# First biases added in PSUM, the middle norm by halves, turned products ahead of the main ones, and the seventh expert summed by GpSimd

## Chip, cores and metric

The kernel runs on the eight cores of one Trainium2 chip. Each core works on one batch element of 256 tokens with 128 channels; all weights are read by every core. The metric is the device time of the slowest core in microseconds (us), the median of several executions.

## What is computed

The reference, cut to what matters. `_layernorm` is the plain one without gains, `_silu` is x times its sigmoid.

```python
mod = (_silu(c) @ wmod).reshape(c.shape[0], 6, 1, -1)
sa, ca, ga, sb, cb, gb = (mod[:, i] for i in range(6))
ga = (2 * (ga >= 0) - 1) * jnp.maximum(jnp.abs(ga), 0.25)      # gb likewise
h = _layernorm(x, axis=-1) * (1 + ca) + sa
x = x + ga * attn(h)            # 12 layers, 16 heads of 8
h = _layernorm(x, axis=-1) * (1 + cb) + sb
x = x + gb * ffn(h)

# attn, a layer (no softmax):
qkv = x @ Wqkv[i].T + bqkv[i]
att = einsum('bhqd,bhkd->bhqk', q, k) * scale
x = einsum('bhqk,bhkd->bhqd', att, v) @ Wproj[i].T + bproj[i] + x

# ffn: softmax over 8 experts, the two best kept and divided by their sum (comb)
for e in range(8):
    a, b = split(h @ W1[e].T + b1[e])
    out = out + ((a * sigmoid(b)) @ Wo.T + bo) * comb[..., e:e + 1]
```

## The kernel before

It is one function with a hand-written stream of instructions for each engine; the order on each engine is the order of the code, and semaphores are the only links between engines. Nothing is scheduled by a planner.

**Head.** SP's queue loads x and then the layers' weights in order (`load_layer`, L172), with the broadcast biases of k and v (`load_biases`, L175) between them. VectorE takes mean and variance of the two token tiles, POOL the root, and VectorE and ScalarE form the normalized tiles `w` (with 1 added). Since attention has no softmax, tokens are needed only through their Gram matrix: TensorE forms the column sums (`ones_g_bank`, two products) and the Gram matrix (`gram`, L350, two products). From these VectorE makes `u0_t` (`u_t` in the profile) by way of `u0_shift`. Every layer then works on 128x128 matrices `t` and `u` only. The biases of k and v of layers 0 and 1 arrive as one row; TensorE spreads it over all partitions by a product with ones (`rows_bank`, L358), ScalarE copies it to `bkv_sb` (L625), and VectorE adds it to layer 0's k (`copy_k`, L775) and gv (L858).

**Layers.** Layer l multiplies k by gv (m), makes q, gq, s, gs, and the next layer's k and gv, for which the product of two layers' weights is formed ahead (`weights_ahead`, L376, 128x256; layer 0 needs the weights of layers 1 and 2). POOL prepares bias tiles (`bias_tiles`, L242).

**Middle.** The attention result of tile t goes to two banks, `attn_act[t]` and `attn_dve[t]` (L502 to L505): ScalarE squares and sums the first (L694) and takes one root for both tiles (L697), VectorE copies the second to `xc1`, takes the reciprocal (L920) and scales a diagonal (`rstd_diag`), by which TensorE turns and scales the tile (`turned_z`). From it VectorE makes `h_hi` (rounded), ScalarE `h_t`, VectorE the rest `h_lo`. POOL makes `x1` from `xc1` (L313).

**Experts.** A unit n is one of 7 experts times one of 2 token tiles. Its bias is written to one of 6 PSUM slots, by TensorE or, for `BY_ACT = (6, 7, 9, 11, 13)`, by ScalarE once the gate of the slot's last user is done (L717 to L722); three products add `h_hi` and `h_lo` parts; ScalarE takes the sigmoid, VectorE multiplies by it and by the expert's share `kept` (`gate`, L946) into `gm`; POOL adds `gm` up into `acc`, expert 1 to 5 (L316). The logits (L541), the two best and the shares (the routing, L958 to L985) are small VectorE steps, each behind the one before.

**Tail.** The eighth expert is computed turned (`turned_part`, `gm_turned`, `turned_product`). `gather` (L563) turns `acc` and expert 6's `gm` into the same bank, ScalarE copies it to `acc_t`, the main products follow, and VectorE builds the output from `x1_bo` (L1008), the main part (`base`, L1021) and the turned part (L1026). SP stores tile 0, ScalarE's queue tile 1.

## Time and profile before

| | before |
|---|---|
| median of 3 executions | 72.01 us (71.91 to 72.07) |
| profiled execution | 71.9 us, span of its slowest core 70.1 us |
| spans of the eight cores | 69.5 to 70.1 us |
| TensorE busy | 65.4 us (93%) |
| VectorE, ScalarE, POOL busy | 42.2, 38.5, 42.1 us |
| moved by DMA | 9.46 MB, mean 135 GB/s |

The profile is one execution, its span runs from the first to the last instruction of a core. PE is TensorE, PEld its weight loads, DVE VectorE, ACT ScalarE, POOL GpSimd, SP the engine that issues most loads. A float32 product takes two passes, which the profile records as two entries each. L with a number is a line of the kernel; the products all have the line of the helper `mm`, so they are told apart by their tiles.

### The profile page before, as it was taken

How to read it: one execution, taken by the hardware profiler on the slowest of the kernel's cores; microseconds unless marked ns; L12 is line 12 of the kernel's file. 1: busy time of each engine (PE TensorE's matmuls, PEld its weight loads, DVE VectorE, ACT ScalarE, POOL GpSimd, SP SyncE). 2: the span in 40 equal slices, each digit the busy share in tenths (PEclk: the TensorE clock that was granted, in tenths of full speed). 3: DMA queues.
4: the chain of work that ended last, by engine and by line, in shares of the span. 5: the costliest groups of instructions: out<-in, count | busy, mean ns of one | idle time of the engine just before them, and what ended most of it. 6: DMA issues, size and time to landing. Idle time of an engine off the chain costs nothing.

```text
span 70.1 us, 1482 instructions; the slowest of 8 cores (69.5 to 70.1 us)
## 1 busy us (share of the span) xinstructions
PE 65.4 (93%) x457; PEld 58.9 (84%) x457; DVE 42.2 (60%) x162; ACT 38.5 (55%) x120; POOL 42.1 (60%) x77
## 2 busy tenths in 40 slices
PE   4996989999999999999999999999999999999950
PEld 4985779999999999999999999889658768889940
DVE  0046185545472828685766858772757999777570
ACT  0654244255344264868685944774982796777400
POOL 6308146057969274999999998398330049995000
PEclk9999999999999999999999999999999999999998
DMA  0889999899999999899730000000000000000002
GB/s 0 178 151 245 255 281 258 234 334 341 375 165 297 299 304 323 270 315 309 276 87 6 0 0 0 0 9 0 0 0 5 0 0 0 0 0 0 9 0 75
DMA packets 5258, 9.46 MB, mean 135 GB/s; under 512 B 1393, under 2 KB 2545, under 8 KB 4994
## 3 DMA queue, kind: packets, MB, share of 16 engines
q1 hardware_dynamic: 4816, 9.15, 46.0%
q10 hardware_dynamic: 434, 0.21, 1.1%
q8 instruction: 4, 0.07, 0.5%
q14 instruction: 4, 0.03, 0.1%
HBM read 9.23 MB, written 0.13 MB: 134 GB/s over the span
## 4 chain that ended last, share of the span: by engine, by line
PE 85%; DMA 5%; DVE 3%; issue 1%; POOL 1%; DVEq 1%; POOLq 0%
PE bank L328 83%; DMA x_sb<-x 5%; PE bank L331 2%; POOL rstd L227 1%; DVE stats L741 1%; DVE u_t L768 1%; DVE u_shift L764 1%; DVEq L45 0%; DVE w L753 0%; DVE base L1021 0%; DVE mean_var L744 0%; DVE var_eps L746 0%; DVE out_sb L1026 0%; DVEq L763 0%; POOLq L230 0%
## 5 line engine op out<-in xcount | busy, mean ns | idle before, releaser
L777 DVE SCALAR_TENSOR_TENSOR k<-bkv_sb,bank 128x128 f32<-128x128 f32 x12 | 3.4, 286 | 10.1 <-PE bank L328 10.1
L254 POOL TENSOR_SCALAR gq_bias<-ones_g,bq_left 128x128 f32<-128x128 f32 x9 | 5.4, 601 | 6.6 <-ACT bq_left_mean L646 6.6
L250 POOL TENSOR_SCALAR gv_bias<-bkv_sb,g_col 128x128 f32<-128x128 f32 x11 | 6.6, 603 | 3.0 <-ACT g_col L630 2.3
L659 ACT ACTIVATE s<-bank 128x128 f32<-128x128 f32 x12 | 3.3, 277 | 9.0 <-PE bank L328 8.9
L257 POOL TENSOR_SCALAR u_bias<-ones_g,beta 128x128 f32<-128x128 f32 x10 | 7.6, 760 | 0.0
L950 DVE SCALAR_TENSOR_TENSOR gm<-bank,kept,sig 128x256 f32<-128x256 f32 x14 | 6.4, 480 | 1.6 <-ACT sig L709 1.5
L328 PE MATMUL bank<-w_sb,tu 128*128 128x128 f32 x44 | 6.9, 275 | 0.0
L328 PE MATMUL bank<-w_sb 128*128 128x256 f32 x22 | 6.6, 381 | 0.0
L328 PE MATMUL bank<-tu,w_sb 128*128 128x128 f32 x42 | 6.5, 275 | 0.0
L709 ACT ACTIVATE sig<-bank 128x256 f32<-128x256 f32 x14 | 5.2, 378 | 2.3 <-PE bank L328 2.3
L328 PEld LDWEIGHTS bank<-w_sb,tu 128*128 128x128 f32 x44 | 6.0, 192 | 0.1
L638 ACT ACTIVATE w_ahead<-bank 128x256 f32<-128x256 f32 x11 | 4.2, 383 | 3.5 <-PE bank L328 3.5
L328 PE MATMUL bank<-w_hi,h_hi 128*128 128x512 f32 x14 | 5.7, 409 | 0.0
L328 PE MATMUL bank<-w_hi,h_lo 128*128 128x512 f32 x14 | 5.6, 402 | 0.0
L322 POOL TENSOR_TENSOR acc<-acc,gm 128x256 f32<-128x256 f32 x8 | 5.6, 733 | 0.0
L328 PEld LDWEIGHTS bank<-tu,w_sb 128*128 128x128 f32 x42 | 5.6, 192 | 0.0
L328 PE MATMUL bank<-gv,k 128*128 128x128 f32 x24 | 5.5, 312 | 0.0
L328 PE MATMUL bank<-w_lo,h_hi 128*128 128x512 f32 x14 | 5.6, 397 | 0.0
L328 PE MATMUL bank<-ones 128*128 128x128 f32 x20 | 4.4, 400 | 1.0 <-POOL ones L213 1.0
L873 DVE TENSOR_TENSOR m<-bank,head_mask 128x128 f32<-128x128 f32 x12 | 3.5, 292 | 2.9 <-PE bank L328 2.9
L284 POOL TENSOR_TENSOR w_lo<-w_sb,w_hi 128x512 fp32r<-128x512 f32 x4 | 5.1, 1270 | 0.0
L651 ACT ACTIVATE w_hi<-w_sb 128x512 fp32r<-128x512 f32 x8 | 5.0, 625 | 0.0
(199 smaller groups left out, 184.4 us busy)
## 6 DMA issues: line engine op xcount, KB each, us to landing
w_sb<-w_layer SPq DMA_DIRECT2D x11, 320.0 KB, 11.1
w_sb<-w_t SPq DMA_DIRECT2D x2, 1024.0 KB, 16.6
bkv_sb<-b_kv SPq DMA_DIRECT2D x2, 512.0 KB, 10.9
b_wide<-b_sel SPq DMA_DIRECT2D x1, 1024.0 KB, 12.8
bkv_sb<-b_kv SPq DMA_DIRECT2D x1, 256.0 KB, 8.4
wmod_sb<-wmod_rest SPq DMA_DIRECT2D x1, 256.0 KB, 18.5
w_sb<-w_layer SPq DMA_DIRECT2D x1, 192.0 KB, 4.6
c_mod_sb<-c_mod ACTq DMA_DIRECT2D x1, 128.5 KB, 3.3
```

Of the source, the lines that this page charges most:

```text
L250: nc.gpsimd.tensor_scalar(gv_bias[:, layer, :], bkv_sb[:, layer, SECOND], g_col[:], None, ALU.mult).then_inc(S["gv_bias_ready"], 1)
L254: nc.gpsimd.tensor_scalar(gq_bias[:, layer, :], ones_g[:], bq_left[:, layer:layer + 1], None, ALU.mult).then_inc(S["gq_bias_ready"], 1)
L257: nc.gpsimd.tensor_scalar(u_bias[:, layer, :], ones_g[:], beta[:, layer:layer + 1], None, ALU.mult).then_inc(S["u_bias_ready"], 1)
L284: nc.gpsimd.tensor_tensor(w1_lo[:, e, :], w1_sb[:, e, :], f32(w1_hi[:, e, :]), ALU.subtract).then_inc(S["low_by_pool"], 1)
L322: nc.gpsimd.tensor_tensor(acc[:, t], before, gm[:, e, t], ALU.add).then_inc(S["acc_step"], 1)
L328: return nc.tensor.matmul(dst, lhs_t, rhs, start=start, stop=stop, skip_group_check=True)
L638: nc.scalar.activation(w_ahead[:, layer % AHEAD, :], spare_bank[:, BOTH], ACT.Copy).then_inc(S["ahead_ready"], 1)
L651: nc.scalar.activation(w1_hi[:, e, :], w1_sb[:, e, :], ACT.Copy).then_inc(S["w1_rounded"], 1)
L709: nc.scalar.activation(sig[:, n % SLOTS, :], unit_slots[:, n % SLOTS, H:H1], ACT.Sigmoid).then_inc(S["sig_ready"], 1)
L777: nc.vector.scalar_tensor_tensor(out=k[:], in0=bkv_sb[:, layer, FIRST], scalar=1.0 / P, in1=k_bank[:, FIRST], op0=ALU.mult, op1=ALU.add).t ...
L873: nc.vector.tensor_tensor(m[:], m_bank[:, FIRST], head_mask[:], ALU.mult).then_inc(S["m_ready"], 1)
L950: nc.vector.scalar_tensor_tensor(out=gm[:, e, t, :], in0=unit_slots[:, n % SLOTS, 0:H], scalar=kept[:, t, e:e + 1], in1=sig[:, n % SLOTS, ...
```

## The change

- x is loaded so that partition p holds tokens 2p and 2p+1 (the stores likewise), in place of p and p+128.
- The bias row of layer 0 is added by products into the banks of k and gv: `plus_inv` (all 1/128) times the row for k, `ones_g` times the row for gv. VectorE copies both banks. The 128x512 product, its bank and ScalarE's copy are gone; layer 1's biases come as a broadcast load behind layer 2's weights, and layer 3's weights now stand ahead of the biases of layers 2 and 3.
- Both column sums stand ahead of both Gram products.
- In the middle, square, root, reciprocal and diagonal go tile by tile; the identity product for tile 1 moves in between the attention products; VectorE makes `h_t` as well; the first products of unit 1 stand ahead of the logits; POOL's `x1` waits for `h_lo`.
- The routing handles both tiles in one instruction at most steps.
- POOL adds experts 1 to 6. `gather` turns only `acc`, tile 0 as soon as its sum is done. The turned products stand ahead of the main ones, with `gather(1)` between their halves, and the output is built from the turned part first. `x1_bo` moves in between the gates of units 10 to 13.

```diff
-            sp.dma_start(x_sb[:], x.rearrange("(t p) c -> p t c", p=P)).then_inc(S["x_in"], 16)
+            sp.dma_start(x_sb[:], x.rearrange("(p t) c -> p t c", t=NT)).then_inc(S["x_in"], 16)
...
             load_layer(2)
+            load_biases(1, 2, "bkv_first_in")
+            load_layer(3)
             load_biases(2, 4, "bkv_second_in")
-            load_layer(3)
             load_biases(4, 8, "bkv_third_in")
...
+            nc.gpsimd.memset(plus_inv[:], 1.0 / P).then_inc(S["plus_inv_built"], 1)
...
-            pool.wait_ge(S["xc1_ready"], NT)
+            pool.wait_ge(S["h_lo_ready"], NT)
             for t in range(NT):
...
-            for e in range(1, TURNED - 1):
+            for e in range(1, TURNED):
...
             mm(ones_g_bank[:, FIRST], ones[:], w[:, 0, FIRST], stop=False)
-            gram(0)
-            pe.wait_ge(S["bkv_rows_in"], 16)
-            mm(rows_bank, ones[:], bkv_rows[:]).then_inc(S["rows_mm"], 1)
             pe.wait_ge(S["w1_ready"], 1)
             mm(ones_g_bank[:, FIRST], ones[:], w[:, 1, FIRST], start=False).then_inc(S["ones_g_mm"], 1)
+            gram(0)
             gram(1).then_inc(S["gram_mm"], 1)
...
-            mm(k_bank[:, FIRST], t0_t[:], w_sb[:, 0, WK]).then_inc(S["k_done"], 1)
+            mm(k_bank[:, FIRST], t0_t[:], w_sb[:, 0, WK], stop=False)
+            pe.wait_ge(S["plus_inv_built"], 1)
+            pe.wait_ge(S["bkv_rows_in"], 16)
+            mm(k_bank[:, FIRST], plus_inv[:], bkv_rows[:, FIRST], start=False).then_inc(S["k_done"], 1)
             mm(q_bank[:, FIRST], w_sb[:, 0, WQ], t0_t[:]).then_inc(S["q_done"], 1)
...
-            mm(gv_bank[:, FIRST], u0_t[:], w_sb[:, 0, WV]).then_inc(S["gv_done"], 1)
+            mm(gv_bank[:, FIRST], u0_t[:], w_sb[:, 0, WV], stop=False)
+            pe.wait_ge(S["ones_g_ready"], 1)
+            mm(gv_bank[:, FIRST], ones_g[:], bkv_rows[:, SECOND], start=False).then_inc(S["gv_done"], 1)
             mm(gq_bank[:, FIRST], w_sb[:, 0, WQ], u0_t[:]).then_inc(S["gq_done"], 1)
...
-            pe.wait_ge(S["bkv_first_ready"], 1)
...
-            residual(attn_dve[1], 1)
...
                 mm(attn_act[t][:, 0:WIDE], w_t[:, tokens(t)], a[:], start=False).then_inc(S["attn_done"], 1)
-            for t in range(NT):
+                if t == 1:
+                    residual(attn_dve[1], 1)
                 mm(attn_dve[t][:, 0:WIDE], w_t[:, tokens(t)], a[:], start=False).then_inc(S["attn_done"], 1)
...
             pe.wait_ge(S["h_hi_ready"], 1)
             hidden_high(0)
             pe.wait_ge(S["h_hi_ready"], 2)
+            hidden_high(1)
             pe.wait_ge(S["h_ready"], 2)
...
             pe.wait_ge(S["small_in"], 64)
             for t in range(NT):
             last.then_inc(S["logit_mm"], 1)
             pe.wait_ge(S["h_lo_ready"], 1)
             hidden_low(0)
-            hidden_high(1)
             pe.wait_ge(S["h_lo_ready"], 2)
             hidden_low(1)
...
             def gather(t):
+                pe.wait_ge(S["acc_step"], (TURNED - 2) * NT + t + 1)
                 for j in range(NJ):
-                    turn(acc_banks[:, t, tokens(j)], acc[:, t, tokens(j)], start=(j == 0), stop=False)
-                for j in range(NJ):
-                    last = turn(acc_banks[:, t, tokens(j)], gm[:, TURNED - 1, t, tokens(j)], start=False)
+                    last = turn(acc_banks[:, t, tokens(j)], acc[:, t, tokens(j)])
                 last.then_inc(S["acc_turned"], 1)
...
-            pe.wait_ge(S["acc_step"], (TURNED - 2) * NT)
-            for t in range(NT):
-                pe.wait_ge(S["gm_ready"], UNITS - 1 + t)
-                gather(t)
+            gather(0)
...
-            pe.wait_ge(S["gm_turned_ready"], 1)
-            for t in range(NT):
-                turned_product(0, t)
+            for j in range(NJ):
+                pe.wait_ge(S["gm_turned_ready"], j + 1)
+                for t in range(NT):
+                    last = turned_product(j, t)
+                if j == 0:
+                    gather(1)
+            last.then_inc(S["turned_mm"], 1)
             for t in range(NT):
                 pe.wait_ge(S["acc_t_ready"], t + 1)
...
-            pe.wait_ge(S["gm_turned_ready"], 2)
-            for t in range(NT):
-                turned_product(1, t).then_inc(S["turned_mm"], 1)
...
-            act.wait_ge(S["rows_mm"], 1)
-            nc.scalar.activation(bkv_sb[:, 0:2, :], rows_bank.rearrange("p (l c) -> p l c", l=2),
-                                 ACT.Copy).then_inc(S["bkv_first_ready"], 1)
...
-                act.wait_ge(S["attn_done"], t + 1)
+                act.wait_ge(S["attn_done"], 2 * t + 1)
...
-            act.wait_ge(S["squared"], NT)
-            nc.scalar.activation(std2[:], var2[:], ACT.Sqrt).then_inc(S["std2_done"], 1)
+                act.wait_ge(S["squared"], t + 1)
+                nc.scalar.activation(std2[:, t:t + 1], var2[:, t:t + 1], ACT.Sqrt).then_inc(S["std2_done"], 1)
...
-            act.wait_ge(S["one_cb_ready"], 1)
-            for t in range(NT):
-                act.wait_ge(S["h_hi_ready"], t + 1)
-                nc.scalar.activation(h_t[:, t * P:(t + 1) * P], turned_z[t], ACT.Identity, bias=mod[:, 0:1],
-                                     scale=one_cb[:]).then_inc(S["h_ready"], 1)
...
-            dve.wait_ge(S["bkv_first_ready"], 1)
-            copy_k(0)
+            dve.wait_ge(S["k_done"], 1)
+            nc.vector.tensor_copy(k[:], k_bank[:, FIRST]).then_inc(S["k_ready"], 1)
             dve.wait_ge(S["gv_done"], 1)
-            dve.wait_ge(S["g_col_ready"], 1)
-            nc.vector.scalar_tensor_tensor(out=gv[:], in0=bkv_sb[:, 0, SECOND], scalar=g_col[:], in1=gv_bank[:, FIRST],
-                                           op0=ALU.mult, op1=ALU.add).then_inc(S["gv_ready"], 1)
+            nc.vector.tensor_copy(gv[:], gv_bank[:, FIRST]).then_inc(S["gv_ready"], 1)
...
-                dve.wait_ge(S["attn_done"], NT + t + 1)
+                dve.wait_ge(S["attn_done"], 2 * t + 2)
                 nc.vector.tensor_copy(xc1[:, t, :], attn_dve[t][:, 0:WIDE]).then_inc(S["xc1_ready"], 1)
-            dve.wait_ge(S["std2_done"], 1)
-            nc.vector.reciprocal(rstd2[:], std2[:]).then_inc(S["rstd2_done"], 1)
-            dve.wait_ge(S["rstd2_done"], 1)
-            for t in range(NT):
+                dve.wait_ge(S["std2_done"], t + 1)
+                nc.vector.reciprocal(rstd2[:, t:t + 1], std2[:, t:t + 1]).then_inc(S["rstd2_done"], 1)
+                dve.wait_ge(S["rstd2_done"], t + 1)
...
-            for t in range(NT):
-                dve.wait_ge(S["h_hi_ready"], t + 1)
-                dve.wait_ge(S["h_ready"], t + 1)
+                nc.vector.tensor_scalar(h_t[:, t * P:(t + 1) * P], turned_z[t], one_cb[:], mod[:, 0:1], ALU.mult,
+                                        ALU.add).then_inc(S["h_ready"], 1)
+            dve.wait_ge(S["h_ready"], NT)
+            for t in range(NT):
...
-            for t in range(NT):
-                nc.vector.tensor_scalar(below[:, t, :], logits(t), largest[:, t, 0:1], None,
-                                        ALU.subtract).then_inc(S["below_ready"], 1)
+            nc.vector.tensor_tensor(below[:], both_logits, each(largest[:, :, 0:1]),
+                                    ALU.subtract).then_inc(S["below_ready"], 1)
+            noted(nc.vector.tensor_tensor(equal[:], both_logits, each(largest[:, :, 1:2]), ALU.is_equal))
+            noted(nc.vector.tensor_tensor(over[:], both_logits, each(largest[:, :, 1:2]), ALU.is_gt))
             dve.wait_ge(S["small_in"], 64)
-            for t in range(NT):
-                noted(nc.vector.tensor_scalar(over[:, t, :], logits(t), largest[:, t, 1:2], 2.0 * E, ALU.is_gt, ALU.mult))
-                noted(nc.vector.scalar_tensor_tensor(out=equal[:, t, :], in0=logits(t), scalar=largest[:, t, 1:2],
-                                                     in1=rank[:], op0=ALU.is_equal, op1=ALU.mult))
             after_noted()
-            noted(nc.vector.tensor_tensor(order[:], over[:], equal[:], ALU.add))
+            noted(nc.vector.tensor_tensor(equal[:], equal[:], each(rank[:].rearrange("p (o e) -> p o e", o=1)), ALU.mult))
+            after_noted()
+            noted(nc.vector.scalar_tensor_tensor(out=order[:], in0=over[:], scalar=2.0 * E, in1=equal[:], op0=ALU.mult,
+                                                 op1=ALU.add))
...
-            for t in range(NT):
-                noted(nc.vector.scalar_tensor_tensor(out=kept[:, t, :], in0=order[:, t, :], scalar=order_top[:, t, 1:2],
-                                                     in1=score[:, t, :], op0=ALU.is_ge, op1=ALU.mult))
+            noted(nc.vector.tensor_tensor(kept[:], order[:], each(order_top[:, :, 1:2]), ALU.is_ge))
+            after_noted()
+            noted(nc.vector.tensor_tensor(kept[:], kept[:], score[:], ALU.mult))
...
-            for n in range(SLOTS + 4, UNITS):
-                gate(n)
             after_noted()
             dve.wait_ge(S["wo_gain_ready"], 1)
             dve.wait_ge(S["x1_ready"], NT)
-            for t in range(NT):
-                nc.vector.scalar_tensor_tensor(out=x1_bo[:, t, :], in0=bo_gain[:], scalar=bo_share[:, t:t + 1],
-                                               in1=x1[:, t, :], op0=ALU.mult, op1=ALU.add).then_inc(S["x1_bo_ready"], 1)
+            for n in range(SLOTS + 4, UNITS):
+                gate(n)
+                if n >= UNITS - 4 and n % 2 == 0:
+                    t = (n - UNITS + 4) // 2
+                    nc.vector.scalar_tensor_tensor(out=x1_bo[:, t, :], in0=bo_gain[:], scalar=bo_share[:, t:t + 1],
+                                                   in1=x1[:, t, :], op0=ALU.mult, op1=ALU.add).then_inc(S["x1_bo_ready"], 1)
...
             dve.wait_ge(S["x1_bo_ready"], NT)
-            for t in range(NT):
+            dve.wait_ge(S["turned_mm"], 1)
+            for t in range(NT):
+                nc.vector.scalar_tensor_tensor(out=base[:, t, :], in0=turned_banks[:, t, FIRST],
+                                               scalar=turned_share[:, t:t + 1], in1=x1_bo[:, t, :], op0=ALU.mult,
+                                               op1=ALU.add).then_inc(S["base_ready"], 1)
+            for t in range(NT):
+                dve.wait_ge(S["base_ready"], t + 1)
                 dve.wait_ge(S["main_mm"], t + 1)
-                nc.vector.scalar_tensor_tensor(out=base[:, t, :], in0=main_banks[:, t, FIRST], scalar=inv[:, t:t + 1],
-                                               in1=x1_bo[:, t, :], op0=ALU.mult, op1=ALU.add).then_inc(S["base_ready"], 1)
-            for t in range(NT):
-                dve.wait_ge(S["base_ready"], t + 1)
-                dve.wait_ge(S["turned_mm"], t + 1)
-                nc.vector.scalar_tensor_tensor(out=out_sb[:, t, :], in0=turned_banks[:, t, FIRST],
-                                               scalar=turned_share[:, t:t + 1], in1=base[:, t, :], op0=ALU.mult,
-                                               op1=ALU.add).then_inc(S["out_ready"], 1)
+                nc.vector.scalar_tensor_tensor(out=out_sb[:, t, :], in0=main_banks[:, t, FIRST], scalar=inv[:, t:t + 1],
+                                               in1=base[:, t, :], op0=ALU.mult, op1=ALU.add).then_inc(S["out_ready"], 1)
```

On TensorE at the start, before; `w` are the normalized token tiles, `t_t` and `u_t` the layers' first matrices, `w_sb` the weights:

```order
L328 MATMUL bank<-w,ones 128x128
L328 MATMUL bank<-w 128x129
L328 MATMUL bank<-bkv_rows,ones 128x512
L328 MATMUL bank<-w,ones 128x128
L328 MATMUL bank<-w 128x129
L328 MATMUL bank<-w_sb,t_t 128x128
L328 MATMUL bank<-t_t,w_sb 128x128
L328 MATMUL bank<-w_sb,u_t 128x128
L328 MATMUL bank<-u_t,w_sb 128x128
```

The same place with the change:

```order
L330 MATMUL bank<-w,ones 128x128 x2
L330 MATMUL bank<-w 128x129 x2
L330 MATMUL bank<-w_sb,t_t 128x128
L330 MATMUL bank<-bkv_rows,plus_inv 128x128
L330 MATMUL bank<-t_t,w_sb 128x128
L330 MATMUL bank<-w_sb,u_t 128x128
L330 MATMUL bank<-bkv_rows,ones_g 128x128
L330 MATMUL bank<-u_t,w_sb 128x128
```

The 128x512 product is gone, the column sums stand together, and two 128x128 bias products stand behind the products for k and gv.

On VectorE at the end of the experts, before; `gm` are the gates, `x_bo` is x1_bo:

```order
L1000 TENSOR_TENSOR turned_share<-kept,inv 128x2
L950 SCALAR_TENSOR_TENSOR gm<-bank,kept,sig 128x256 x5
L1008 SCALAR_TENSOR_TENSOR x_bo<-bo_gain,bo_share,x 128x128 x2
L1015 SCALAR_TENSOR_TENSOR gm_turned<-bank,b_cols,sig_turned 128x256 x2
L1021 SCALAR_TENSOR_TENSOR base<-bank,inv,x_bo 128x128 x2
L1026 SCALAR_TENSOR_TENSOR out_sb<-bank,turned_share,base 128x128 x2
```

The same place with the change:

```order
L993 TENSOR_TENSOR turned_share<-kept,inv 128x2
L939 SCALAR_TENSOR_TENSOR gm<-bank,kept,sig 128x256 x2
L1002 SCALAR_TENSOR_TENSOR x_bo<-bo_gain,bo_share,x 128x128
L939 SCALAR_TENSOR_TENSOR gm<-bank,kept,sig 128x256 x2
L1002 SCALAR_TENSOR_TENSOR x_bo<-bo_gain,bo_share,x 128x128
L939 SCALAR_TENSOR_TENSOR gm<-bank,kept,sig 128x256
L1009 SCALAR_TENSOR_TENSOR gm_turned<-bank,b_cols,sig_turned 128x256 x2
L1015 SCALAR_TENSOR_TENSOR base<-bank,turned_share,x_bo 128x128 x2
L1021 SCALAR_TENSOR_TENSOR out_sb<-bank,inv,base 128x128 x2
```

The two x1_bo stand behind the gates of units 10 and 12, and base and output have exchanged their parts.

On TensorE at the very end, before; `acc` is POOL's sum, `acc_t` its turned copy:

```order
L331 MATMUL bank<-ident,acc 128x128 x2
L331 MATMUL bank<-ident,gm 128x128 x2
L331 MATMUL bank<-ident,acc 128x128 x2
L331 MATMUL bank<-ident,gm 128x128 x2
L328 MATMUL bank<-wo_gain,gm_turned 128x128 x2
L328 MATMUL bank<-wo_gain,acc_t 128x128 x4
L328 MATMUL bank<-wo_gain,gm_turned 128x128 x2
```

The same place with the change:

```order
L333 MATMUL bank<-ident,acc 128x128 x2
L330 MATMUL bank<-wo_gain,gm_turned 128x128 x2
L333 MATMUL bank<-ident,acc 128x128 x2
L330 MATMUL bank<-wo_gain,gm_turned 128x128 x2
L330 MATMUL bank<-wo_gain,acc_t 128x128 x4
```

Four transposes are gone, those of tile 1 stand between the turned products, and the main products come last.

## Rows read from the trace of the kernel before

**Rows 1.** The page's first line.

```profile
span 70.1 us, 1482 instructions; the slowest of 8 cores (69.5 to 70.1 us)
```

**Rows 2.** Busy time by stretch: length, PE, PEld, DVE, ACT, POOL, clock.

```profile
10.38:48.60 38.22, 38.19 (x310) 36.54 (x309) 24.00 (x94) 21.98 (x74) 29.40 (x48) 1.00 0.65 194
```

**Rows 3.** Timeline of the head, core 4: start, us, engine, line, operation.

```profile
6.70 0.46 PE L328 MATMUL bank<-w,ones 128*128 128x128 f32 x2 [0.70 <-DVE w L753]
...
7.22 1.02 PE L328 MATMUL bank<-bkv_rows,ones 128*128 128x512 f32 x2
...
8.08 0.39 PE L328 MATMUL bank<-w,ones 128*128 128x128 f32 x2
...
8.52 0.39 PE L328 MATMUL bank<-w_sb,t_t 128*128 128x128 f32 x2
8.57 0.35 DVE L764 TENSOR_SCALAR u_shift<-bank,shift 128x128 f32<-128x128 f32 x1 [1.62 <-PE bank L328]
...
8.96 0.35 DVE L768 SCALAR_TENSOR_TENSOR u_t<-bank,one_ca,u_shift 128x128 f32<-128x128 f32 x1
...
10.38 0.46 PE L328 MATMUL bank<-gv,k 128*128 128x128 f32 x2
```

**Rows 4.** DMA issues of the page: KB each, us from issue to landing.

```profile
bkv_sb<-b_kv SPq DMA_DIRECT2D x1, 256.0 KB, 8.4
...
c_mod_sb<-c_mod ACTq DMA_DIRECT2D x1, 128.5 KB, 3.3
x_sb<-x SPq DMA_DIRECT2D x1, 128.0 KB, 3.5
```

**Rows 5.** Timeline of the head, core 0.

```profile
2.23 0.91 SPq L173 DMA_DIRECT2D w_sb<-w_layer  x2
...
11.36 0.60 PE L328 MATMUL bank<-w_sb 128*128 128x256 f32 x2
```

**Rows 6.** DMA issues of core 0, second layer's weights.

```profile
w_sb<-w_layer SPq DMA_DIRECT2D x1, 320.0 KB, 8.4
```

**Rows 7.** DMA issues of core 7, second layer's weights.

```profile
w_sb<-w_layer SPq DMA_DIRECT2D x1, 320.0 KB, 8.2
```

**Rows 8.** Costliest groups of the page: busy us, mean ns, idle before.

```profile
L250 POOL TENSOR_SCALAR gv_bias<-bkv_sb,g_col 128x128 f32<-128x128 f32 x11 | 6.6, 603 | 3.0 <-ACT g_col L630 2.3
```

**Rows 9.** Timeline from the logits to unit 7, core 4.

```profile
52.66 0.58 PE L328 MATMUL bank<-wg_sb,h_t 128*128 128x8 f32 x4
...
53.28 0.25 DVE L960 MAX8 largest<-bank 128x8 f32<-128x8 f32 x2 [0.33 <-PE bank L328]
...
55.61 2.05 DVE L950 SCALAR_TENSOR_TENSOR gm<-bank,kept,sig 128x256 f32<-128x256 f32 x5
...
57.64 0.19 PEld L328 LDWEIGHTS bank<-w_hi,h_hi 128*128 128x128 f32 x1 [0.26 <-ACT bank L721]
```

**Rows 10.** Timelines of VectorE and POOL where both read SBUF, core 4.

```profile
34.04 0.71 DVE L805 TENSOR_TENSOR w_lo<-w_sb,w_hi 128x512 fp32r<-128x512 f32 x1
34.43 0.80 POOL L257 TENSOR_SCALAR u_bias<-ones_g,beta 128x128 f32<-128x128 f32 x1
...
60.39 0.15 DVE L999 TENSOR_TENSOR bo_share<-two,inv 128x2 f32<-128x2 f32 x1
60.46 0.75 DVE L1000 TENSOR_TENSOR turned_share<-kept,inv 128x2 f32<-128x2 f32 x1
```

**Rows 11.** Timeline of the tail, core 4.

```profile
58.36 5.61 POOL L322 TENSOR_TENSOR acc<-acc,gm 128x256 f32<-128x256 f32 x8
...
63.24 0.48 DVE L950 SCALAR_TENSOR_TENSOR gm<-bank,kept,sig 128x256 f32<-128x256 f32 x1 [0.35 <-ACT sig L709]
...
63.94 0.48 DVE L950 SCALAR_TENSOR_TENSOR gm<-bank,kept,sig 128x256 f32<-128x256 f32 x1 [0.21 <-ACT sig L709]
...
64.34 0.60 DVE L1008 SCALAR_TENSOR_TENSOR x_bo<-bo_gain,bo_share,x 128x128 f32<-128x128 f32 x2
...
67.46 0.61 DVE L1026 SCALAR_TENSOR_TENSOR out_sb<-bank,turned_share,base 128x128 f32<-128x128 f32 x2
```

31 lines of the change are left out of this document (17 added, 14 removed).

## Prediction, made before the changed kernel ran

> **What bounds the kernel now.** I read the page's head first, then the busy times by stretch, then the timeline of core 4 (the slowest) at the start, in the middle and at the end, and last the landing times of the first loads. Clock times below are core 4's unless a core is named. The eight spans lie between 69.5 and 70.1 us [rows 1]: what counts is the slowest. From 10.38 to 48.60 TensorE is busy for 38.19 of 38.22 us at full granted clock [rows 2]: the twelve layers are bound by TensorE's own stream. The change alters none of its instructions there, so an earlier start moves the whole loop as it is, if its loads are there. What can be won lies ahead of 10.38, between the loop and the experts' products, and behind these.
>
> **The head.** The first column sum is issued at 6.70, and the first layer's product k·gv at 10.38 [rows 3]. Between them TensorE turns the bias rows into a 128x512 product at 7.22, whose successor starts at 8.08: the queue is held for 0.86 us, and behind it stand the second column sum, the second Gram product, and VectorE's u_shift at 8.57 [rows 3].
>
> The change takes that product out and puts both column sums ahead of both Gram products. Products of 128 columns start 0.22 us apart (8.08 and 8.52 with one between) and are out 0.39 after their start [rows 3]. So the second column sum starts at 6.92 and is out at 7.31, and u_shift starts at 7.41 instead of 8.57. The Gram products start at 7.14 and 7.36 and are out at 7.75, so u_t starts at 7.85 instead of 8.96, 1.1 us earlier. k, its new bias product and q (7.58, 7.80, 8.02) fit in ahead of it. gv follows u_t by 0.4, at 8.25, and the new bias product behind it gives 0.22 back; gq and two identity products follow as now, and k·gv starts near 9.5: **0.9 us earlier**. VectorE doesn't bind: it copies gv at about 8.95 to 9.25. ScalarE loses the copy of the bias rows, which nothing on the path needs any more. POOL clears half as much, fills one more 128x128 tile, and then still waits for the variance: nothing.
>
> x arrives as 128 pieces of 1 KB instead of 256 of 512 B. The nearest row is c_mod, of the same size in 128 pieces, issued with it: 3.3 against 3.5 us [rows 4]. That bounds this edit between 0 and 0.2 us; I count 0, since the next wait would take it. The stores write the same pieces as now: nothing.
>
> What is late next is the second layer's weights, the second of the two loads whose issue begins at 2.23; it is issued at about 2.7. On core 0 the product that needs them (128x256) starts at 11.36 [rows 5], and they land 8.4 us after issue [rows 6], at 11.1. Core 0 is the earliest core (69.5). After the change it asks at 10.45 and waits until 11.2: it wins 0.2, to 69.3. Core 7's landed after 8.2 us [rows 7], at 10.9; cores with spans of 70.1 ask some 0.5 us later than core 0, at about 11.0 after the change, and win the 0.9, to 69.2. So the slowest core wins **0.8**; bounds 0.2 (a slow core with core 0's margin) and 1.1 (x and the weights 0.2 earlier).
>
> The bias broadcast of layer 1 is now a load of 128 KB in SP's queue behind those weights, in place of half of a load of 256 KB that landed 8.4 us after its issue at 3.2 [rows 4], 11.6; with half of it to go it lands between 10.6 and 11.5. POOL's two bias tiles (0.60 us each [rows 8]) end by 11.8 to 12.7, when VectorE asks for them at about 12.2 and 12.7. I count nothing; it costs 0.3 us if the load is that much later. The rest of SP's queue is put back by 128 KB, a quarter of the half megabyte behind it.
>
> **The middle.** By halves, the four attention products become tile 0, 0, 1, 1 with an identity product among them, so the last starts 0.22 later, and the first root, reciprocal and diagonal come sooner by as much. But TensorE issues four bias products ahead of the first turned tile either way, and the second tile's diagonal comes no sooner. VectorE then makes h_hi and h for both tiles alone, four steps one behind another, where ScalarE shared them. I find the end of h, and so the logits, where they are now, at 52.66 [rows 9]. The second tile's first two products move ahead of the logits and fill 0.46 us of idle TensorE; but unit 7 waits for a bias that ScalarE writes after the first gates (TensorE's load idles 0.26 us at 57.64 for it [rows 9]), so that time is only waited out there. The routing sets all that follows: 2.33 us from the first maximum at 53.28 to the first gate at 55.61 [rows 9]. Of its 13 small instructions two go, while a step is added to the chain: 0.2 less in all.
>
> Against that, POOL's x1 (two instructions of 0.6 us) moves from beside the diagonals to behind h_lo, beside the routing. Its price is not in the trace; two rows bound it. VectorE's turned_share, 128x2 from two SBUF tiles, took 0.75 us from 60.46 on, through a whole POOL addition (0.70), where bo_share, of the same shape, took 0.15 just before [rows 10]. On the other side w_lo, 128x512 from two SBUF tiles, began at 34.04 inside a POOL instruction of x1's kind (a tile times a column) and ended at 34.75, 0.3 behind the end of that one, where the next starts at 34.43 [rows 10]. 512 elements don't fit into 0.3 us, which x1_bo takes for 128 [rows 11], so w_lo cannot have waited for the end. The rank product meets x1's second instruction: 0 by w_lo, 0.4 by turned_share. x1 is of the kind that w_lo met, but the routing has four such steps, so I take 0.1. Middle: **-0.1**, bounds -0.25 and +0.2.
>
> The Trainium skill (SBUF — State Buffer, Who interferes with whom) says that a VectorE instruction with two SBUF inputs contends with a GpSimd instruction that reads SBUF, and that the later of the two is blocked for the whole of the other. By that rule the rank product waits out x1, the middle costs 0.2 and the time would be 71.4. By that rule turned_share is explained and w_lo is not: it did not wait for the end of its neighbour.
>
> **The tail.** POOL adds at 0.70 apiece without a gap up to 63.98 [rows 11], so two more additions would end at 65.4. Undisturbed, then: transposes of tile 0 at 64.8, turned products at 65.1, transposes of tile 1 at 65.5 (0.22), turned products (0.44), main products (0.88) until 67.1, the second output done at 67.6 against 68.07 [rows 11]: -0.47. Four transposes go, and the turned products no longer come last.
>
> But x1_bo, also from two SBUF tiles, moves from 64.34, where POOL had ended, in between the gates, where POOL adds [rows 11]. Here turned_share is the nearer row: the same kind of neighbour. The first x1_bo, behind gate 10, costs nothing if it waits 0.5 us, since gate 12 waits for ScalarE at 63.24. But it puts the additions back by its 0.30. The second asks at 63.72, behind gate 12; the running addition, put back, ends at 64.25; x1_bo runs to 64.55, and gate 13 moves from 63.94 to 64.5 [rows 11]. The twelfth addition then starts at 65.25 and ends at 65.95. From its end TensorE needs 0.1 + 0.22 + 0.44 + 0.88 and 0.2 to come out, and VectorE 0.4: 68.2. If POOL is put back by 0.20 each time, as u_bias was beside w_lo (0.80 [rows 10], where bias tiles take 0.60), 68.0. I take **0**, bounds -0.47 and +0.15.
>
> **Sum.** -0.8 - 0.1 + 0 = -0.9 us. The profiled execution took 71.9 with a span of 70.1; the median is 72.01, and the same difference on it gives **71.1 us**.
>
> **The rivals.** (1) Additions and x1_bo do not hinder each other: tail -0.47, middle -0.2, 70.5 us. For it: w_lo. Against: turned_share. (2) On a slow core the second layer's weights, or the bias broadcast, land as late against their use as core 0's: head -0.3, 71.6. For it: landings differ from core to core. Against: core 7's, late as it is, comes in time. (3) Slower: POOL becomes the bound of the tail. The end is POOL's last addition plus 2.2 us, so the 0.9 of head and middle is used up once that ends at 66.75, which is when additions come 0.82 apart instead of 0.70; at 0.84 the time is 72.3. For it: u_bias, put back by VectorE. Against: beside the gates the additions keep 0.70. (4) The new bias products and the load order eat what the head wins, and nothing is seen: 72.0. Against: 0.86 us of a queue that everything waits for.
>
> **How the numbers follow.** Forecast 0.50 (70.8 to 71.4), rival 1 0.30, rival 2 0.11, rival 3 0.05, rival 4 0.04. The range 70.3 to 71.6 takes in the forecast, rival 1 with its bounds and half of rival 2. A measurement of this kernel can tell some 0.2%, 0.15 us, from no change. Faster: 0.50 + 0.30 + 0.10 = 0.90; same 0.05; slower 0.05.
>
> **What would show it.** Right: u_t near 7.85 and k·gv near 9.5 on core 4; core 0 idle ahead of the second 128x256 product; logits to first gate 0.1 us closer; x1_bo of 0.6 us and more; the last addition near 65.0 on the new clock (65.95 less 0.9). Wrong: x1_bo of 0.3 us and the last addition half a microsecond sooner (rival 1), TensorE idle for loads on cores 4 to 7 (rival 2), additions 0.8 us apart (rival 3).

## The result, and the profile after

The ratio is **0.9945**, 95% interval 0.9920 to 0.9971, or 0.4 us faster than before's 72.06 us. The forecast was 71.1, with a range that ended at 71.6: by the ratio the direction held, and more than half of the gain is missing. Every ratio leaves out slow executions, those with one die held back by a lower clock and those over 1.5% above the fastest of their kernel: six of the changed kernel's 20, among them the profiled one (72.42 us) and one of 73.33 us, both at full clock, so some of the very waits that follow are not in it. The medians of all 20 executions, 72.0 and 72.06 us, show no gain.

The profiled execution took 72.42 us: spans of 69.1 to 69.6 us on six cores, 70.1 on core 1 and 70.7 on core 7, where before all lay between 69.5 and 70.1 [rows 1]. The missing gain is a matter of single cores. The page of core 7 names it in its chain and in the first of its groups:

```profile
span 70.7 us, 1480 instructions; the slowest of 8 cores (69.1 to 70.7 us)
...
PE 65%; DMA 16%; DVE 5%; SPq 4%; POOL 3%; issue 2%; ACT 1%; DVEq 0%; ACTq 0%
...
L252 POOL TENSOR_SCALAR gv_bias<-bkv_sb,g_col 128x128 f32<-128x128 f32 x11 | 6.6, 603 | 7.8 <-DMA bkv_sb<-b_kv 7.8
```

16% of the chain that ended last is a DMA, and GpSimd's bias tiles wait 7.8 us in all for `bkv_sb`, the bias broadcasts (5.99 the first and 1.78 the second, below). Now a core that does not wait, core 4 (start, duration, engine, line, tile; the bracket is the idle time before it and what ended it):

```profile
7.74 0.35 DVE L757 SCALAR_TENSOR_TENSOR u_t<-bank,one_ca,u_shift 128x128 f32<-128x128 f32 x1
...
9.36 0.43 PE L330 MATMUL bank<-gv,k 128*128 128x128 f32 x2
11.18 0.62 POOL L252 TENSOR_SCALAR gv_bias<-bkv_sb,g_col 128x128 f32<-128x128 f32 x1 [4.45 <-DMA bkv_sb<-b_kv]
...
12.77 0.47 PE L330 MATMUL bank<-gv,k 128*128 128x128 f32 x2
```

u_t is 1.2 us and the first k·gv 1.02 us earlier than in [rows 3]. The biases land at 11.2 and cost nothing. The same stretch on core 7:

```profile
9.23 0.43 PE L330 MATMUL bank<-gv,k 128*128 128x128 f32 x2
...
12.37 0.29 DVE L766 SCALAR_TENSOR_TENSOR k<-bkv_sb,bank 128x128 f32<-128x128 f32 x1 [1.80 <-DMA bkv_sb<-b_kv]
12.53 0.62 POOL L252 TENSOR_SCALAR gv_bias<-bkv_sb,g_col 128x128 f32<-128x128 f32 x1 [5.99 <-DMA bkv_sb<-b_kv]
...
13.25 0.29 DVE L773 TENSOR_TENSOR gv<-bank,gv_bias 128x128 f32<-128x128 f32 x1 [0.60 <-POOL gv_bias L252]
...
13.69 0.46 PE L330 MATMUL bank<-gv,k 128*128 128x128 f32 x2 [0.91 <-DVE gv L773]
...
15.69 0.61 POOL L252 TENSOR_SCALAR gv_bias<-bkv_sb,g_col 128x128 f32<-128x128 f32 x1 [1.78 <-DMA bkv_sb<-b_kv]
```

Core 7 starts before core 4. Then VectorE's k waits for the layer-1 biases until 12.37, gv waits for GpSimd's tile behind them, and TensorE stands for 0.91 us: the second k·gv comes at 13.69, 0.9 behind core 4's. The biases of layers 2 and 3 land at 15.6, and layer 2 takes 0.5 longer for them. Distances between successive k·gv, worked out from their starts:

| us from k·gv to k·gv | layer 0 to 1 | 1 to 2 | 2 to 3 | 3 to 4 |
|---|---|---|---|---|
| before, all cores | 3.44 | 3.25 | 3.15 | 3.20 |
| after, cores 2 to 6 | 3.41 | 3.25 | 3.15 | 3.39 |
| after, core 0 | 3.74 | 3.25 | 3.15 | 3.39 |
| after, core 1 | 4.51 | 3.31 | 3.15 | 3.39 |
| after, core 7 | 4.46 | 3.31 | 3.64 | 3.38 |

Two things stand out: the waits of cores 7, 1 and (0.33) 0, and 0.19 us on every core from layer 3 to 4.

The page of core 7 also shows what its DMA moved, in slices of 1.77 us from the span's start:

```profile
GB/s 0 210 146 282 120 81 339 368 317 286 221 272 309 350 335 365 271 334 373 244 90 20 0 0 0 9 0 0 0 0 0 5 0 0 0 0 0 9 0 74
```

While the biases are due, in the fifth and sixth slice, it is 120 and 81 GB/s. From 7.0 to 10.5 us core 7 moved 102 GB/s, core 1 114 and core 5 162, with the DMA engines busy throughout (0.95 to 1.04); the other five cores moved 274 to 331, and before's eight 249 to 285. The two cores with the latest biases are the two with the least data moved.

From the last copy of the layers on, all eight cores agree within 0.04 us:

| us | before | after |
|---|---|---|
| copy of a (ScalarE) to first maximum | 5.09 | 5.20 |
| first maximum to first gate | 2.33 | 2.26 |
| first gate to end of the last output step | 12.47 | 12.43 |

The middle has lost 0.04 us and the tail won 0.04. So core 4's output is done at 67.19 instead of 68.07, 0.9 us earlier, and which core comes last differs from run to run. In the executions behind the ratio the slowest core's span lies 0.7 us above the median core's (69.95 and 69.2); in before it was 0.3 (70.2 and 69.9).

The tail on core 4:

```profile
57.52 7.10 POOL L324 TENSOR_TENSOR acc<-acc,gm 128x256 f32<-128x256 f32 x10
...
59.62 0.76 DVE L993 TENSOR_TENSOR turned_share<-kept,inv 128x2 f32<-128x2 f32 x1
...
61.28 0.62 DVE L1002 SCALAR_TENSOR_TENSOR x_bo<-bo_gain,bo_share,x 128x128 f32<-128x128 f32 x1
...
62.81 0.54 DVE L1002 SCALAR_TENSOR_TENSOR x_bo<-bo_gain,bo_share,x 128x128 f32<-128x128 f32 x1
```

Beside the additions one x1_bo takes 0.54 to 0.62 us, where two took 0.60 behind them [rows 11]; but the additions take 0.71 apiece, where they took 0.70, and end at 64.62.

### The profile page after: what moved, and what is told of

It reads as the page before. It is cut to its first block, busy times and chain, and to the rows that moved or that the text cites. A ratio compares the mean times of both kernels' runs of the same rounds, so it can differ in the third digit from the quotient of the medians.

```text
span 70.7 us, 1480 instructions; the slowest of 8 cores (69.1 to 70.7 us)
## 1 busy us (share of the span) xinstructions
PE 65.7 (93%) x455; PEld 59.5 (84%) x455; DVE 43.0 (61%) x163; ACT 37.1 (52%) x118; POOL 43.5 (61%) x80
## 4 chain that ended last, share of the span: by engine, by line
PE 65%; DMA 16%; DVE 5%; SPq 4%; POOL 3%; issue 2%; ACT 1%; DVEq 0%; ACTq 0%
PE bank L330 64%; DMA bkv_sb<-b_kv 16%; SPq L173 2%; PE bank L333 1%; DVE out_sb L1021 1%; ACT bank L710 1%; POOL gv_bias L252 1%; POOL u_bias L259 1%; POOL gq_bias L256 1%; DVE gm L939 1%; SPq L176 1%; SPq L180 1%; SPq L179 1%; DVE base L1015 1%; SPq L178 1%
## 5 line engine op out<-in xcount | busy, mean ns | idle before, releaser
L766 DVE SCALAR_TENSOR_TENSOR k<-bkv_sb,bank 128x128 f32<-128x128 f32 x11 | 3.2, 288 | 10.7 <-PE bank L330 8.9
L654 ACT ACTIVATE s<-bank 128x128 f32<-128x128 f32 x12 | 3.3, 278 | 10.8 <-PE bank L330 10.7
L330 PE MATMUL bank<-tu,w_sb 128*128 128x128 f32 x42 | 7.0, 282 | 0.2 <-DVE tu L788 0.2
L324 POOL TENSOR_TENSOR acc<-acc,gm 128x256 f32<-128x256 f32 x10 | 7.1, 750 | 0.0
L330 PEld LDWEIGHTS bank<-ones 128*128 128x128 f32 x20 | 4.2, 312 | 1.0 <-POOL ones L214 1.0
## 6 DMA issues: line engine op xcount, KB each, us to landing
bkv_sb<-b_kv SPq DMA_DIRECT2D x2, 512.0 KB, 12.2
```

The lines of the kernel that those rows point to most:

```text
L324: nc.gpsimd.tensor_tensor(acc[:, t], before, gm[:, e, t], ALU.add).then_inc(S["acc_step"], 1)
L330: return nc.tensor.matmul(dst, lhs_t, rhs, start=start, stop=stop, skip_group_check=True)
L654: nc.scalar.activation(s[:], s_bank[:, FIRST], ACT.Copy).then_inc(S["s_ready"], 1)
L766: nc.vector.scalar_tensor_tensor(out=k[:], in0=bkv_sb[:, layer, FIRST], scalar=1.0 / P, in1=k_bank[:, FIRST], op0=ALU.mult, op1=ALU.add).t ...
```

## The experiments

**Who ate the head's gain.** Four kernels against each other: the layer-1 broadcast on another queue, the same broadcast from rows of its own, the head alone, and no layer-1 broadcast at all.

e1_act_queue: layer-1 biases on ScalarE's queue, behind silu_bc, instead of SyncE's; those of layers 2 and 3 stand ahead of layer 3's weights again.
```diff
-            load_biases(1, 2, "bkv_first_in")
+            act.dma_start(bkv_sb[:, 1:2, :], b_kv[1:2].partition_broadcast(P)).then_inc(S["bkv_first_in"], 16)
```


> Theory A (the bias broadcasts of layers 1 to 3 come late on one or two cores, and those cores set the time): issued on ScalarE's queue at about 4.7 us the layer-1 row lands by 9 us on every core, the layers 2 and 3 have the place in SyncE's queue that they had before, VectorE's k of layer 1 waits for no DMA, and the time is 0.8 to 1.0 us under before (ratio 0.986 to 0.989). Theory B (the middle and the tail ate the gain): the waits go but the ratio stays near 0.9945. Theory C (the broadcast itself is slow because every partition reads one row): the layer-1 row may still land after 11 us on some core, and the ratio stays between 0.990 and 0.995.

76.31 us, ratio 1.058 (1.053 to 1.063): far on the other side of theory A's number. The biases came not by 9 us but between 13.2 and 14.8, on all cores: a late broadcast sets the time, and another queue is no cure. On five cores TensorE's clock fell after the wait, which adds to the time (last section).

e3_own_rows: the bias rows stand 128 times in DRAM, so that each partition reads an address of its own; the rest is the changed kernel.
```diff
-                sp.dma_start(bkv_sb[:, first:end, :], b_kv[first:end].partition_broadcast(P)).then_inc(S[name], 16)
+                sp.dma_start(bkv_sb[:, first:end, :], b_kv[first:end].rearrange("l p c -> p l c")).then_inc(S[name], 16)
```


> The bias rows lie 128 times in DRAM, so that each partition reads an address of its own; queue, order and bytes are those of the changed kernel. Theory C (128 reads of one row are what is slow): landings of the layer-1 biases after 12 us go on all cores, ratio to before 0.986 to 0.990. Theory A with the queue and the shared bandwidth as the reason: landings and ratio stay as they are, 0.993 to 0.997.

71.19 us, **0.9891** (0.9866 to 0.9917). Core 7 again:

```profile
9.19 0.43 PE L330 MATMUL bank<-gv,k 128*128 128x128 f32 x2
9.58 0.62 POOL L252 TENSOR_SCALAR gv_bias<-bkv_sb,g_col 128x128 f32<-128x128 f32 x1 [3.06 <-DMA bkv_sb<-b_kv]
11.76 0.61 POOL L252 TENSOR_SCALAR gv_bias<-bkv_sb,g_col 128x128 f32<-128x128 f32 x1 [0.66 <-DMA bkv_sb<-b_kv]
...
12.60 0.47 PE L330 MATMUL bank<-gv,k 128*128 128x128 f32 x2
```

GpSimd's first tile starts between 9.6 and 10.5 on the eight cores, against 10.5 to 12.5 in the changed kernel; layer 0 to 1 takes 3.41 everywhere, and the slowest core is 0.25 us above the median one.

e4_head_only: before with the head of the change. e9_head_own: the same with rows of its own.

> Before with the head of the change alone (x layout, biases of layer 0 in PSUM, layer-1 biases as a broadcast ahead of layer 3). Theory A: the head gains 0.9 to 1.0 us on a core that does not wait and loses most of it on the slowest: ratio 0.993 to 0.998, about the whole change's. Theory B (middle and tail cost 0.4 to 0.6 us together): the head alone does better than the whole change, ratio 0.987 to 0.990.

> Before with the head of the change alone and the bias rows 128 times in DRAM. If the late broadcasts were all that ate the head's gain, and middle and tail give next to nothing between them (0.04 us lost and 0.05 us won by the intervals on single cores), it stands where the whole change with these rows stands: ratio 0.988 to 0.991, where the head alone gave 1.0061. If the middle and the tail gave the gain of that run: 0.995 or more.

1.0061 (1.0037 to 1.0085) and **0.9883** (0.9850 to 0.9917). The head alone is slower than before: its cores lie between 68.8 and 71.0 us, and on the three longest (70.3 to 71.0) VectorE's k of layer 1 waits 1.6 to 2.8 us for `bkv_sb`. The same head with other rows to read wins 0.84 us, all that the whole change wins with them: 1.3 us hang on whether 128 partitions read one row.

The one row does not delay every core. In e4_head_only GpSimd's first tile starts at 12.7 to 13.3 on those three cores and at 9.6 to 10.9 on the other five, much as with rows of their own (9.4 to 10.7 in e9_head_own). From 7.0 to 10.5 us the three moved 85 to 122 GB/s and the five 269 to 323; with rows of their own all sixteen cores of e3_own_rows and e9_head_own moved 273 to 338. So on some cores, which differ from execution to execution, all loads of that stretch come late, and not the biases alone.

e5_psum_layer1: layer-1 biases added in PSUM by two more products.
```diff
+                        mm(k_bank[:, FIRST], plus_inv[:], bkv_rows[:, 2 * P:3 * P], start=False, stop=False)
...
+                    mm(gv_bank[:, FIRST], ones_g[:], bkv_rows[:, 3 * P:4 * P], start=False, stop=False)
```


> The layer-1 biases are added in PSUM too, by two more products from the row that already comes on ScalarE's queue; no broadcast of layer 1, and layers 2 and 3 keep their old place ahead of layer 3's weights. Theory A: no core waits for biases in layer 1, the layer starts of all cores lie within 0.3 us of each other until layer 2, ratio 0.985 to 0.989. Theory B: ratio stays near 0.9945. If the two products (0.4 us of TensorE) are on the path of layer 0, 0.2 to 0.4 us of that is lost again.

71.23 us, 0.9906 (0.9875 to 0.9937): without the broadcast the gain is there too. The two products show as 3.72 us from layer 0 to 1 (4.13 on core 0, which waits for layer 2's weights as well). In return this kernel has 3.20 us from layer 3 to 4, and 2.07 from first maximum to first gate, the shortest of all: two stalls of VectorE, which come below, are missing in it.

e6_act_own, e7_before_own: the same rows under ScalarE's queue, and under before.

> The layer-1 biases on ScalarE's queue, as in the run where they landed at 13.2 to 14.8 us, but each partition reads an address of its own. Theory C (the reads of one row are what is slow): they land by 10 us on all cores, ratio to before 0.985 to 0.990. Theory Q (a second queue gets little of the DMA engines while SyncE's queue is full): they still land after 12 us, and the ratio stays at 1.02 to 1.06.

> Before with the bias rows 128 times in DRAM. Nothing in before waits for these transfers at the places that set its time: if the cure works only where the change made a core wait, the ratio is 0.998 to 1.001; if the reads of one row slow the weights behind them as well, so that before pays too, 0.990 to 0.996.

1.006 (1.0024 to 1.0097) and 1.0019 (1.0004 to 1.0034). The first ratio rests on two of seven executions, of 72.5 us; the other five took 74.1 to 76.3, each with a core at a mean clock of 0.975 to 0.977. On ScalarE's queue k of layer 1 now starts at 11.9 to 12.9 instead of 13.2 to 14.8: the rows are half of that story and the second queue, served slowly beside a full one, the other. In before, the 256 KB load lands 6.7 to 7.8 us after its issue instead of 7.3 to 8.6, and nothing gets faster: one row read by all partitions is about 1 us slower there too, but nothing waited for it.

q1_bias_first: the broadcast as it is, ahead of layer 2's weights.
```diff
-            load_layer(2)
             load_biases(1, 2, "bkv_first_in")
+            load_layer(2)
```


> The changed kernel, broadcast as it is, with the layer-1 biases ahead of layer 2's weights in SyncE's queue instead of behind them. If place in the queue is enough, no core waits for the biases of layer 1, and the ratio is 0.988 to 0.991. If layer 2's weights come late in their place (the prediction's second rival), TensorE idles 0.3 to 0.8 us ahead of the second 128x256 product on some core, and the ratio stays at 0.993 to 1.000.

73.27 us (median; before 72.02). Now the weights are late, on core 0 of its profile by

```profile
13.05 0.67 PE L330 MATMUL bank<-w_sb 128*128 128x256 f32 x2 [2.25 <-DMA w_sb<-w_layer]
```

and k·gv of layer 1 comes at 15.03. This core moved 102 GB/s from 7.0 to 10.5 us. Five of the six executions have a core of 71.5 us or more; that it waits for the same there is inferred, only this one left a trace. The queue's order only chooses which load is late.

**x's layout.** e8_x_old: e3_own_rows with the old layout of x and of the output.

> The changed kernel with the bias rows 128 times in DRAM (0.9891 with the new layout of x), but x and the output in the old layout, pieces of 512 B. The prediction counted the layout as nothing, between 0 and 0.2 us: ratio 0.989 to 0.992. By the landings of x (3.4 to 3.9 us after the change, 3.8 to 4.3 before) it is worth 0.3 to 0.5 us: ratio 0.993 to 0.997.

0.9910 (0.9888 to 0.9931) against 0.9891: 0.14 us by the middle values, with overlapping intervals, so not told apart from nothing; inside the 0 to 0.2 that the prediction gave it.

**Middle and tail alone,** as the diff has them, on before.

> Before with the middle of the change alone (second norm and routing by halves). By the steps of the prediction: routing gains 0.2 us, GpSimd's x1 beside VectorE's rank product gives 0.1 back, ratio 0.997 to 0.9995. Theory B (the middle ate part of the head's gain): 1.003 or more. No late transfer is in it, so all cores should lie together as in before.

> Before with the tail of the change alone (seventh expert summed by GpSimd, products of the turned expert first). By the prediction 0 (ends -0.47 and +0.15 us), by the trace of the changed kernel -0.05: ratio 0.998 to 1.001. Theory B: the 12 additions of GpSimd bound the tail and cost 0.3 us or more, ratio 1.004 or over.

The middle: 1.0021 (1.0003 to 1.0039), slower by 0.15 us. By the stretches of the table above: 5.20, **2.44**, 12.46. The tail: 1.0047 (1.0018 to 1.0075), although its spans are no longer than before's (slowest core 70.2 against 70.3, first gate to end 12.42). What lies around the span grew instead, from 1.78 to 2.16 us in the median; no other kernel did that, and no view shows why. It stays open.

m2_x1_early: the middle alone, with GpSimd's x1 back behind the attention output.
```diff
-            pool.wait_ge(S["h_lo_ready"], NT)
+            pool.wait_ge(S["xc1_ready"], NT)
```


> The middle alone, but GpSimd's x1 stays where it was, behind the attention output. If VectorE's rank product waits for x1 (0.47 us idle ahead of it at 54.14 us on core 0 of the middle alone), the routing from first maximum to first gate shrinks from 2.44 us to 2.05 to 2.15, and the ratio from 1.0021 to 0.996 to 0.999. Rival (the 0.47 us is a wait of VectorE on its own results): still 2.4 us and 1.002.

1.0030 (1.0013 to 1.0046), and 2.44 us: nothing moved. On core 0, GpSimd and then VectorE:

```profile
50.51 1.27 POOL L313 TENSOR_SCALAR x<-xc 128x128 f32<-128x128 f32 x2 [1.66 <-DVE xc L911]
...
53.88 0.17 DVE L962 TENSOR_TENSOR over<-bank,largest 128x16 f32<-128x16 f32 x1
54.51 0.17 DVE L966 TENSOR_TENSOR equal<-equal,rank 128x16 f32<-128x16 f32 x1 [0.47 <-DVE over L962]
```

x1 is over at 51.8, and VectorE still stands idle for 0.47 us ahead of the rank product. The clash of the prediction is not what makes it wait. Nor does the rank product take longer beside x1: on core 4 of the changed kernel it starts at 53.24, inside x1 (52.29 to 53.49), and takes 0.18 us, against 0.17 here.

**Two stalls of VectorE.** In the changed kernel, core 0:

```profile
18.86 0.29 DVE L782 TENSOR_TENSOR tu<-bank,beta_mean 128x128 f32<-128x128 f32 x1
19.34 0.29 DVE L788 TENSOR_TENSOR tu<-bank,u_bias 128x128 f32<-128x128 f32 x1 [0.19 <-issue]
...
53.12 0.18 DVE L962 TENSOR_TENSOR equal<-equal,rank 128x16 f32<-128x16 f32 x1
53.52 0.18 DVE L964 SCALAR_TENSOR_TENSOR order<-over,equal 128x16 f32<-128x16 f32 x1 [0.23 <-DVE equal L962]
```

The first is the 0.19 us from layer 3 to 4, and "issue" says that the engine waited for nothing the profile knows. d1_one_wait_more adds one satisfied wait at the start of VectorE's program to e3_own_rows.
```diff
+            dve.wait_ge(S["ones_built"], 1)
             dve.wait_ge(S["x_in"], 16)
```


> The changed kernel with the bias rows 128 times in DRAM, and one more wait, long satisfied, at the start of VectorE's program: nothing else. Two stalls of VectorE are open: 0.18 us in layer 3 (layer 3 to 4 in 3.39 us, 3.20 before the change) and 0.2 to 0.4 us between the first maximum and the order step, which stayed when GpSimd's x1 was moved away. If they hang on where an instruction stands in VectorE's program, one place more gives the positions of before in layer 3 and those of the middle alone in the routing: layer 3 to 4 in 3.20 us, first maximum to first gate 2.44 us instead of 2.26, ratio about 0.989. If they hang on other engines or on data, nothing moves: 3.39 and 2.26.

0.9893 (0.9859 to 0.9927); core 0:

```profile
19.12 0.29 DVE L783 TENSOR_TENSOR tu<-bank,beta_mean 128x128 f32<-128x128 f32 x1
19.35 0.29 DVE L789 TENSOR_TENSOR tu<-bank,u_bias 128x128 f32<-128x128 f32 x1
...
52.91 0.16 DVE L959 TENSOR_TENSOR over<-bank,largest 128x16 f32<-128x16 f32 x1
53.55 0.18 DVE L963 TENSOR_TENSOR equal<-equal,rank 128x16 f32<-128x16 f32 x1 [0.47 <-DVE over L959]
```

One instruction that does nothing takes the stall out of layer 3 (3.20 us on all cores) and makes the routing 2.44 us instead of 2.26, its stall now ahead of the rank product, as in the middle alone. Both hang on where an instruction stands in VectorE's program.

**A better version,** built on e3_own_rows. b1_best: h_t on ScalarE again, x1 where it was, u tiles of layers 1 to 3 ahead of GpSimd's wait. b2_best_tail: besides, tile 1's seventh expert summed in TensorE's transposes again, tile 1 first, x1_bo behind the turned gates. b3_waits_shifted: besides, three implied waits less in layer 0 of VectorE's program and one satisfied wait more ahead of the second norm.
```diff
+            for layer in range(1, 4):
+                u_tile(layer)
             pool.wait_ge(S["bkv_first_in"], 16)
...
+                    if e == TURNED - 1 and t == 1:
+                        continue
...
-            dve.wait_ge(S["t0_ready"], 1)
...
-                    dve.wait_ge(S["beta_ready"], 1)
-                    dve.wait_ge(S["u0_ready"], 1)
...
+            dve.wait_ge(S["ones_built"], 1)
             dve.wait_ge(S["mod2_copied"], 1)
```


> The changed kernel with the bias rows 128 times in DRAM, GpSimd's u tiles of layers 1 to 3 ahead of its wait for the broadcast (layer 3 to 4 in 3.20 us instead of 3.39), h_t on ScalarE again (0.11 us up to the first maximum), x1 behind the attention output again (0.23 us of routing). If the three add up, 0.5 us under the run with the rows 128 times: ratio 0.981 to 0.984. If they hide behind each other, 0.986 to 0.989.

> The same, with a tail in which GpSimd's last addition is summed by TensorE's transposes of tile 1 (eleven additions instead of twelve), tile 1 is turned first, and x1_bo stands behind the turned gates where VectorE waits anyway. If GpSimd's chain of additions bounds the tail, 0.25 to 0.4 us under the run above: ratio 0.976 to 0.980. If TensorE's own products bound it, no difference.

> The best version so far (0.9865) with three waits of VectorE taken out in layer 0 that other waits already imply, and one satisfied wait put in ahead of the second norm, so that its instructions stand where they stood in the run with the layer-1 biases in PSUM, which had neither stall. If position decides: layer 3 to 4 in 3.20 us, first maximum to first gate 2.07 us, 0.35 to 0.4 us less, ratio 0.981 to 0.983. If not: 3.39, 2.26 and 0.9865.

0.9888 (0.9866 to 0.9910), 0.9865 (0.9844 to 0.9887) and **0.9817** (0.9782 to 0.9853), 70.75 us: 1.3 us under before, and more than the change wins. The first two intervals overlap with that of e3_own_rows (0.9891), so what their parts give is read from the stretches. A late core is still possible: one of b3's five executions took 72.49 us, with one core of 70.8 and the others under 68.9. b1 got back the 0.11 us of h_t (5.08) and nothing else: layer 3 to 4 stayed at 3.40 with GpSimd's tiles made early, and the routing at 2.27 with x1 away. b2's stretch from the first gate is 12.21 us instead of 12.43. b3 has 3.20 us in layer 3 and 2.21 in the routing, where 2.07 was expected. Its tail, core 4:

```profile
57.00 6.31 POOL L331 TENSOR_TENSOR acc<-acc,gm 128x256 f32<-128x256 f32 x9
...
64.13 0.60 DVE L1026 SCALAR_TENSOR_TENSOR x_bo<-bo_gain,bo_share,x 128x128 f32<-128x128 f32 x2
...
65.87 0.61 DVE L1037 SCALAR_TENSOR_TENSOR out_sb<-bank,inv,base 128x128 f32<-128x128 f32 x2
```

GpSimd is done at 63.3, and both x1_bo behind it take 0.60 us together.

## Why the prediction was wrong

**The head's own gain: right.** 0.9 us were summed; core 4 shows 1.02 at k·gv and u_t at 7.74 for 7.85. From the first column sum to k·gv it takes 2.80 us, as summed; the 0.14 on top is there because that sum starts at 6.56 instead of 6.70. That core 4's end is 0.9 us earlier too, the forecast total, is luck: layer 3 took back 0.19 that nobody had counted, and the middle lost where it should have won.

**The step that failed:** "I count nothing" for the layer-1 biases, with the SyncE queue behind them left uncosted. It took the landing of half of a 256 KB load for the landing of 128 KB, and a row of one core for all of them; by its own later bound GpSimd's second tile ended at 12.7, the moment at which it was asked for, and there was no margin. On the chip the layer-1 biases were there between 10.5 and 12.4 and those of layers 2 and 3 up to 15.6. The price it named, 0.3 us, was mis-sized as well: core 7 paid 1.05 in layer 0 and 0.5 in layer 2. Before, a PSUM product supplied layer 1, and the first broadcast needed was that of layer 2, 3 us later; the change moved the need forward by a layer as well as by 0.9 us. Rival 2 named the mechanism, with 71.6 us, and had 0.11 of the chance; the same head with 1.0061 and 0.9883 shows that this is where the gain went. That all loads of a core can slow at once (102 GB/s against some 300) was in no rival. Its sign, "TensorE idle for loads on cores 4 to 7", was seen on core 7, and on core 1.

**Layer 2's weights as the next wait: right, but second.** Core 0 waited, though 0.33 us (3.74 instead of 3.41 in layer 0) where 0.75 were counted; others paid more for biases.

**The middle: the total missed by 0.14 us, with two errors in it.** "I find the end of h, and so the logits, where they are now" was off by 0.11: four steps on VectorE are not covered, as b1 shows by giving h_t back. The routing was forecast 0.1 shorter, 0.2 less for its steps and 0.1 back for x1, and is 0.07 shorter. The steps were about right: without a stall the routing takes 2.07 (e5), 0.26 less. What took 0.19 back is not x1, since with x1 moved away the wait stays (m2). The Trainium skill (SBUF — State Buffer, Who interferes with whom) says that a VectorE instruction with two SBUF inputs contends with a GpSimd instruction that reads SBUF, and that the later of the two waits out the other. x1_bo agrees with it, 0.54 to 0.62 us beside an addition and 0.30 without; w_lo [rows 10] did not, nor did the rank product, with its 0.18 us inside x1.

**The tail: the number right, by luck.** 0 was forecast, and the cores show -0.04. x1_bo took what was said; but GpSimd's additions were not put back, and end at 64.62 instead of 65.05. They were to set the end, 2.24 us later by the prediction's count; it came 2.57 later, since TensorE's transposes of tile 1 start at 65.00 only, behind turned products that start at 64.48. The additions' end 0.43 too late and the way from there 0.33 too short nearly cancel. Rival 1's undisturbed tail is not there, rival 3's 0.8 us per addition neither.

**Unforeseen:** 0.19 us in layer 3 on every core, from the position of VectorE's instructions.

## What to carry to other kernels

A step that gets earlier must be priced by its inputs: list each transfer that it waits for with its landing on every core, and with eight cores let the latest set the margin, not the median. Replacing a product in PSUM by a load moves work into the fullest queue at its fullest time; two small products (0.3 us here) cost less than the wait. When a wait is put down to a neighbour, move the neighbour before believing it.
